# One output in each of five rounds made by ScalarE alone, lengths on the diagonal of the pooling weights, and a wide product for the coefficients

### What is the reference?

```python
def L0(y, zX, zY, zR):          # y: (2, 2048, 512)
    lap_x = left - 2.0 * y + right          # reflect at the edges, along the 512
    lap_y = above - 2.0 * y + below         # reflect at the edges, along the 2048
    return zX * lap_x + zY * lap_y + zR * y * (1.0 - y)

def L1(hidden, W1, b1, v, prompt_type_ids):
    scores = jnp.einsum('bsa,a->bs', jnp.tanh(hidden @ W1 + b1), v)
    mask = jnp.where(pt == 0, l <= j, jnp.where(pt == 1, l >= j, l != j))
    p = softmax(where(mask, scores, NEG_INF), axis=-1)
    cnt = sum(mask, axis=-1)
    return jnp.einsum('bjl,bld->bjd', p, hidden) / cnt[..., None]

x = x + L0(x, zX, zY, zR)
x = x + L1(x, W1, b1, v, type)
```

### What was edited?

Three things are done together. (1) The coefficients' three DMAs land in a zeroed strip of XT, and the matmul that spreads them over the partitions is 128 by 256 wide in place of 1 by 6; two small DMAs that nothing reads are added; the counts and the columns of ones are made by ScalarE instead of VectorE. (2) The lengths of a group are made of a product of totals into one row, a copy of that row by ScalarE into row 0 of e, and one triangular product; the totals stand where the lengths stood, the lengths one pooled product later. (3) For the fourth output of the groups 1 to 5 ScalarE makes the length without its row 0, GpSimd adds it times the identity to the pooling weights, so that the pooled product holds the tile itself times its length, and ScalarE alone writes the output as factor times the product.

```diff
+        def scaled(j):
+            return j % GB == GB - 1 and 1 <= j // GB < KG - 2
...
+            def total_as_row(k):
+                i = GB * k
+                act.wait_ge(s_tot, k + 1)
+                act.wait_ge(s_M, GB * k + GB)
+                nc.scalar.activation(e[0:1, i:i + GB], sps[0:1, LT + i:LT + i + GB], ACT.Copy).then_inc(s_row, 1)
...
+            def last_length(k):
+                i = GB * k + GB - 1
+                act.wait_ge(s_L, k + 1)
+                if k >= 2:
+                    act.wait_ge(s_diag, k - 1)
+                nc.scalar.activation(length[:, :], sps[:, LC + i:LC + i + 1], ACT.Copy,
+                                     scale=cnt0[:, 2 * k + 1:2 * k + 2]).then_inc(s_len, 1)
+
+            def output_scaled(j):
+                i = in_order(j)
+                act.wait_ge(s_U, j + 1)
+                act.wait_ge(s_f, j // GB + 1)
+                if j >= OS:
+                    act.wait_ge(s_store[j // 2 % 3], 16 * (j // OS))
+                nc.scalar.activation(outs[:, j % OS, :], bank(j), ACT.Copy, scale=fac[:, i:i + 1]).then_inc(s_oa, 1)
...
+            def counts():      # on ScalarE; was on VectorE
+                act.wait_ge(s_pat, 1)
+                nc.scalar.activation(cnt[:, 0:FULL + 1], cnti[:, 0:FULL + 1], ACT.Copy).then_inc(s_cnt, 1)
+                nc.scalar.activation(cnt0[:, :], cnti[:, 0:FULL], ACT.Copy).then_inc(s_cnt, 1)
+                ...
             squared_first()
+            counts()
...
             for k in range(1, KG):          # ScalarE
                 tanh(k)
+                total_as_row(k - 1)
                 ...
+                if scaled(j + 3):
+                    last_length(k - 1)
                 counted(k - 1)
                 ...
                     carry(j + 2)
                     carry(j + 3)
+                    if scaled(j + 3):
+                        output_scaled(j + 3)
...
+            def lengths_in(k):              # GpSimd
+                to = M4[:, k % 2, GB - 1, :]
+                pool.wait_ge(s_M, GB * k + GB)
+                pool.wait_ge(s_len, k)
+                link(pool.tensor_scalar(diag[:, :], ident[:, :], length[:, 0:1], None, ALU.mult))
+                pool.tensor_tensor(to, to, diag[:, :], ALU.add).then_inc(s_diag, 1)
...
             for k in range(1, KG):          # GpSimd
                 if 2 * k + 5 < PAIRS:
-                    local(2 * k + 5)
+                    left_right(2 * k + 5)
+                if scaled(GB * k - 1):
+                    lengths_in(k - 1)
+                if 2 * k + 5 < PAIRS:
+                    above_below(2 * k + 5)
                 sums(k)
...
             def middle(j):                  # VectorE
                 output(j)
-                output(j + 1)
+                if not scaled(j + 1):
+                    output(j + 1)
...
+            def totals(k):                  # TensorE
+                ...
+                mm(sps[0:1, LT + i:LT + i + GB], scl[:, 0:1], cs[:, :, 2 * k:2 * k + 2], start=True, stop=True).then_inc(s_tot, 1)
+
             def lengths(k):
+                pe.wait_ge(s_row, k + 1)
                 ...
-                mm(to, triC[:, 0, :], e[:, i:i + GB], start=True, stop=False)
-                mm(to, onesC[:, 0, :], cs[:, :, 2 * k:2 * k + 2], start=False, stop=True).then_inc(s_L, 1)
+                mm(to, maskT[:, 0, :], e[:, i:i + GB], start=True, stop=True).then_inc(s_L, 1)
...
-            warm(256)
+            warm(512)
             pe.wait_ge(s_one, 2)
             pe.wait_ge(s_small, 48)
-            mm(zall, unit, zrow[:, :, :], start=True, stop=True).then_inc(s_zall, 1)
-            warm(512)
+            mm(zwide, hTz[:, :], zrows, start=True, stop=True).then_inc(s_zall, 1)
+            warm(256, 256)
             stencil_first()
...
             for k in range(1, KG):          # TensorE
                 w1_product(k)
+                totals(k - 1)
                 ...
-                lengths(k - 1)
                 pooled(j)
+                lengths(k - 1)
...
-            lengths(KG - 1)
+            totals(KG - 1)
             for j in range(GB * (KG - 1), LAST):
+                if j == LAST - 2:
+                    lengths(KG - 1)
                 pooled(j)
```

More of the change, by code:

```diff
@@ L73, in build @@
         maskT = sb("maskT", [P, 2, P])
-        triC = sb("triC", [P, 2, P])
-        onesC = sb("onesC", [P, 3, P])
+        triC = sb("triC", [P, P])
+        onesC = sb("onesC", [P, 2, P])
         scl = sb("scl", [P, 2])
@@ L80, in build @@
         vb = sb("vb", [A, 2])
-        zrow = sb("zrow", [1, 3, NB])
         vabs = sb("vabs", [A, 1])
@@ L90, in build @@
         cnt = sb("cnt", [P, FULL + 2])
+        cnt0 = sb("cnt0", [P, FULL])
+        length = sb("length", [P, 1])
+        diag = sb("diag", [P, P])
         e = sb("e", [P, TILES])
@@ L129, in build @@
         unit = hTz[0:1, :]
+        zrows = XT[:, S // 2:S // 2 + 2 * P]
+        zrow = zrows[0:1, 0:3 * NB].rearrange("o (q n) -> o q n", n=NB)
         rows = M4[0:1, 1, 0:2, :]
         zall, col = sps[:, 256:262], sps[:, 268:270]
+        zwide = sps[:, 256:256 + 2 * P]
         total, tall = sps[:, 264:265], sps[:, 265:267]
+        LT = 272
         s_x = [[sem(f"s_x_slot{k}_{h}") for h in range(2)] for k in range(XS)]
@@ L137, in build @@
         s_edge = sem("s_edge")
+        s_touch = sem("s_touch")
         s_ti = sem("s_ti")
@@ L150, in build @@
         s_set = sem("s_set")
+        s_zset = sem("s_zset")
         s_z = sem("s_z")
@@ L157, in build @@
         s_scl = sem("s_scl")
+        s_cnt = sem("s_cnt")
         s_nscl = sem("s_nscl")
@@ L194, in build @@
         s_cs = sem("s_cs")
+        s_tot = sem("s_tot")
+        s_row = sem("s_row")
         s_L = sem("s_L")
@@ L205, in build @@
         s_o = sem("s_o")
+        s_len = sem("s_len")
+        s_diag = sem("s_diag")
+        s_oa = sem("s_oa")
         s_store = [sem(f"s_store{k}") for k in range(OS // 2)]
@@ L247, in scored, with by_scalar, by_vector @@
             return sps[:, 0:GB] if k == 0 else hps[:, 0:GB]
+        def scaled(j):
+            return j % GB == GB - 1 and 1 <= j // GB < KG - 2
+        def by_scalar(j):
+            return sum(scaled(q) for q in range(j + 1))
+        def by_vector(j):
+            return j + 1 - by_scalar(j)
         def carried(j):
@@ L315, in load @@
                 for h in (FIRST, 1 - FIRST):
+                    if p == 0 and h != FIRST:
+                        load_coefficients()
                     n, r = place(2 * p + h)
@@ L318, in load, with load_coefficients @@
                     sp.dma_start(to[up:P, h, :], x[n, r - 1 + up:r - 1 + P, :]).then_inc(done[h], 16)
+            def load_coefficients():
+                sp.wait_ge(s_zset, 1)
+                sp.dma_start(zrow[:, 1, :], zY.rearrange("(o n) -> o n", o=1)).then_inc(s_small, 16)
+                sp.dma_start(zrow[:, 2, :], zR.rearrange("(o n) -> o n", o=1)).then_inc(s_small, 16)
             def load_last():
@@ L340, in store @@
                 n, r = place(in_order(j))
-                sp.wait_ge(s_o, j + 2)
+                sp.wait_ge(s_o, by_vector(j + 1))
+                if by_scalar(j + 1) > 0:
+                    sp.wait_ge(s_oa, by_scalar(j + 1))
                 both = out[:, r:r + R, :].rearrange("n r d -> r n d")
@@ L346, in store_single @@
                 src, done = outs[:, j % OS, :], s_store[j // 2 % 3]
-                sp.wait_ge(s_o, TILES + 1 if j == LAST else j + 1)
+                sp.wait_ge(s_o, by_vector(LAST) + 1 if j == LAST else by_vector(j))
                 if j == LAST:
@@ L352, in store_single @@
                     sp.dma_start(out[n, r:r + R, :], src[1:R + 1, :]).then_inc(done, 16)
-            sp.dma_start(zrow[:, 1, :], zY.rearrange("(o n) -> o n", o=1)).then_inc(s_small, 16)
-            sp.dma_start(zrow[:, 2, :], zR.rearrange("(o n) -> o n", o=1)).then_inc(s_small, 16)
             load(0)
@@ L375, in _ @@
                 sp.wait_ge(s_store[q], stored(q))
+            sp.wait_ge(s_touch, 32)
         def x_there(eng, p, h):
@@ L384, in _ @@
         def _(act):
+            act.dma_start(XT[0:16, 0:A], x[1, 0:16, 0:A]).then_inc(s_touch, 16)
+            act.wait_ge(s_zset, 1)
             act.dma_start(zrow[:, 0, :], zX.rearrange("(o n) -> o n", o=1)).then_inc(s_small, 16)
@@ L388, in _ @@
                 act.dma_start(xin[at:at + 1, 0:NB, 0, :], x[:, row:row + 1, :].rearrange("n o d -> o n d")).then_inc(s_edge, 16)
+            act.dma_start(XT[0:16, A:2 * A], W1[0:16, :]).then_inc(s_touch, 16)
             act.dma_start(rows[:, 0, :], v.rearrange("(o a) -> o a", o=1)).then_inc(s_rows, 16)
@@ L522, in masks @@
                 act.wait_ge(s_mk, 1)
-                nc.scalar.activation(triC[:, :, :], maskT[:, :, :], ACT.Copy).then_inc(s_mk, 1)
+                nc.scalar.activation(triC[:, :], maskT[:, 1, :], ACT.Copy).then_inc(s_mk, 1)
                 act.wait_ge(s_mk, 2)
```

(72 more changed lines are left out.)

### Where does the old version spend its time?

One profiled execution on the slowest core, in us unless ns is written; L12 is line 12 of the kernel. 1 busy time (PEld: TensorE's weight loads), 2 busy tenths in 40 slices (PEclk: granted clock), 3 DMA queues, 4 the chain that ended last, 5 costly groups with the idle time before them and its releaser, 6 DMA issues. The chain is left out here.

```text
span 106.1 us, 1666 instructions
## 1 busy us (share of the span) xinstructions
PE 98.0 (92%) x414; PEld 58.7 (55%) x414; DVE 88.4 (83%) x124; ACT 81.1 (76%) x198; POOL 65.6 (62%) x63
## 2 busy tenths in 40 slices
PE   5999999989999999999999999998999899999910
PEld 2524495964784467466645674665466646664600
DVE  4799997998697888999999999999999993328850
ACT  0647987899978898988897699987978883598500
POOL 5669959699899999969796969794900100010000
PEclk9999999999999999999999999999999999999985
DMA  1979999999999999999999999860505052315782
GB/s 8 299 223 367 380 406 424 417 415 419 405 419 347 378 276 407 402 409 401 405 395 422 385 410 380 310 218 15 195 6 195 0 195 85 119 45 174 255 263 95
DMA packets 10136, 30.15 MB, mean 284 GB/s; under 512 B 709, under 2 KB 1223, under 8 KB 10125
## 3 DMA queue, kind: packets, MB, share of 16 engines
q1 hardware_dynamic: 10060, 29.96, 75.7%
q10 hardware_dynamic: 64, 0.07, 0.2%
HBM read 21.64 MB, written 8.39 MB: 283 GB/s over the span
## 5 line engine op out<-in xcount | busy, mean ns | idle before, releaser
L681 POOL TENSOR_TENSOR lr<-xin 128x1020 f32<-128x1020 f32 (+1 forms) x16 | 29.3, 1833 | 4.5 <-DMA xin<-in_x 4.5
L690 POOL TENSOR_TENSOR sq<-xin 128x1024 f32<-128x1024 f32 (+1 forms) x13 | 29.6, 2279 | 1.3 <-DMA xin<-in_x 1.3
L1176 PE MATMUL U<-X,M 128*128 128x512 f32 x60 | 29.4, 610 | 0.0
L1112 PE MATMUL hps<-x1T,W1s 128*128 128x512 f32 (+1 forms) x72 | 29.1, 547 | 0.0
L903 DVE SCALAR_TENSOR_TENSOR outs<-U,fac,X 128x512 f32<-128x512 f32 x30 | 21.6, 747 | 4.7 <-ACT X L499 3.7
L1112 PEld LDWEIGHTS hps<-x1T,W1s 128*128 128x128 f32 x72 | 13.2, 190 | 13.5 <-issue 10.8
L499 ACT ACTIVATE X<-U 1x512 f32<-1x512 f32 x29 | 16.6, 584 | 4.7 <-PE U L1176 4.5
L1099 PE MATMUL tps<-ident,X 128*128 128x128 f32 x132 | 17.7, 275 | 1.4 <-DVE X L850 1.1
L1099 PEld LDWEIGHTS tps<-ident,X 128*128 128x128 f32 x132 | 15.1, 142 | 6.8 <-issue 4.5
L437 ACT ACTIVATE x1T<-tps 128x512 f32<-128x512 f32 x33 | 17.8, 589 | 1.3 <-PE tps L1099 1.2
L850 DVE SCALAR_TENSOR_TENSOR X<-lr,z,xps 128x1024 f32<-128x1024 f32 (+1 forms) x13 | 16.1, 1239 | 0.4
(11 more groups left out here) (121 smaller groups left out, 93.4 us busy)
## 6 DMA issues: line engine op xcount, KB each, us to landing
xin<-in_x SPq DMA_DIRECT2D x11, 1536.0 KB, 10.4
out<-outs SPq DMA_DIRECT2D x14, 504.0 KB
xin<-in_x SPq DMA_DIRECT2D x5, 512.0 KB, 7.7
out<-outs SPq DMA_DIRECT2D x4, 252.0 KB
xin<-in_x SPq DMA_DIRECT2D x2, 256.0 KB, 3.2
xin<-in_x SPq DMA_DIRECT2D x2, 252.0 KB
xin<-in_x SPq DMA_DIRECT2D x4, 66.0 KB
W1s<-in_L_cond_W SPq DMA_DIRECT2D x1, 256.0 KB, 7.6
```

Of the source, the lines that this page charges most:

```text
L681: pool.tensor_tensor(to[:, :, 1:D - 1], src[:, :, 0:D - 2], src[:, :, 2:D], ALU.add).then_inc(s_lr, 1)
L690: pool.tensor_tensor(sq[:, p % 3, 0:w, :], x3[:, p % XS, 0:w, 0, :], x3[:, p % XS, 0:w, 2, :], ALU.add).then_inc(s_ud, 1)
L1112: last = mm(hps[:, part], W1s[:, c, :], x1T[:, k % 2, c, part], start=(c == 0), stop=(c == DC - 1))
L1176: mm(bank(j), M4[:, k % 2, i - GB * k, :], X1[:, i, :], start=True, stop=True).then_inc(s_U, 1)
```

### How fast was the old version?

| what | before |
|---|---|
| median of 3 runs | 108.11 us (107.7 to 108.16) |
| the profiled execution's own time | 107.82 us |
| its span | 106.1 us |
| PE busy | 98.0 us (92%) |
| DVE busy | 88.4 us (83%) |
| ACT busy | 81.1 us (76%) |
| POOL busy | 65.6 us (62%) |
| read and written | 21.64 MB, 8.39 MB |

### Faster or slower?

The kernel now needs 0.67% more time.

| what | before | after |
|---|---|---|
| median, 13 runs each | 107.95 us (107.43 to 108.37) | 108.91 us (108.03 to 110.64) |
| ratio after to before, 95% interval | | 1.0067 (1.0037 to 1.0096) |
| the profiled execution's own time | 107.82 us | 108.66 us |
| its span | 106.1 us | 106.9 us |
| PE, DVE, ACT, POOL busy | 98.0, 88.4, 81.1, 65.6 us | 98.5, 83.2, 85.9, 70.9 us |

The kernel became slower by 0.67%. Some executions take 1.5% or more over the fastest of the same kernel; every ratio and interval in this document leaves them out, the medians and ranges don't. VectorE lost 5.2 us of work, and ScalarE and GpSimd gained 4.8 and 5.3 us.

A forecast was written before the change was run, and what follows sets the result against it. The prediction took VectorE to pace the rounds, with every engine nearly full: 108.11 - 1.2 (rounds) + 0 (start) + 0.4 (end) = 107.3 us, range 105.9 to 108.8 us.

The forecast's parts named there:

- VectorE paces the rounds, so 0.25 us a round are gained: Middle rounds: one of four outputs leaves VectorE, 0.70 us each in five rounds; 5 x 0.25 = 1.2 us gained.
- this ring: Middle rounds: evict waits on ScalarE's 1.21 us product into xps, itself awaiting the previous evict; 1.40 us shrinks to about 1.25.
- ScalarE has room for 1 us a round: Middle rounds: ScalarE gets an output, a length and a row of totals, about 1 us; 0.63 us idle before its product.
- The prediction's way to slower: Rounds: ScalarE becomes longest, delays cost 0.2 us a round more than VectorE saves; 109.5 us. Slower by over 0.5%: chance 0.19.
- The start comes to zero: Start: any gain from moved counts is lost at 28.97 us, where VectorE waits 0.91 us for GpSimd; put at 0.
- The end costs 0.4 us: End: last lengths behind two pooled products move the multiply at 97.02 us to about 98.0; 0.4 us lost after absorbing waits.
- The signs of the sum: Whole kernel: 1.2 us gained in the rounds, 0 in the start, 0.4 us lost at the end.

### Why was the prediction wrong?

The prediction was 107.3 us, 0.8 us faster, in a range of 105.9 to 108.8 us; the kernel took 108.91 us and became slower by 0.67%. The main cause of the measured loss is the later coefficients: with their DMAs first and their product narrow again, without the zeroed strip and the two idle DMAs, and all else of the change kept, the kernel took 0.9975 of the time before instead of 1.0067, 1.0 us less. The second cause is a full queue on ScalarE in one round: with four small instructions moved behind the product that VectorE waits for, the kernel took 0.9998, 0.7 us less. Both together gave 0.9886, in four runs.

That is 1.2 us under the kernel before, so the change also has a gain in it, which the late coefficients hid. The traces put it to the counts, now made by ScalarE; no run moved them alone. With early coefficients VectorE begins the first evict at 6.79 or 6.81 us, where before it began at 7.72 us behind the counts. In the trace with both edits the last output starts 0.79 us earlier than before: 0.84 us are won up to the sixth pair's multiply, 0.21 us between the third reciprocal and the last pair, where before had a wait of 0.20 us, and 0.15 and 0.11 us are lost in between and at the end. Behind the last output it is 3.2 us instead of 3.8. The two small losses the traces put to the late lengths. In the changed kernel they are 0.10 us between 23 and 51 us (a delay of 0.58 us grows to 0.68 us) and 0.11 us at the end, and with all outputs back on VectorE they are 0.09 and 0.10 us, so they do not come from ScalarE's outputs; no run took the late lengths away alone.

**VectorE paces the rounds, so 0.25 us a round are gained: wrong, the gain is zero.** The prediction took the time from one reciprocal to the next, with VectorE 98% busy, as VectorE's. But where the fourth output was taken out, VectorE also stood in a ring through one pair of PSUM banks, and the ring took just as long: ScalarE's product into xps (1.21 us), then a multiply, an addition and the evict on VectorE (1.23, 1.29, 1.28 us), and only then may ScalarE write xps again. Two outputs of 1.40 us together had filled the ring's one gap on VectorE exactly. Before, from the start of an evict at 54.98 us to the next multiply at 57.58 us it was 2.60 us; after, with one output less in between, from 55.66 to 58.26 us it was 2.60 us too, and VectorE waited 0.66 us for ScalarE. The prediction had named this ring, but reckoned the gap as 1.25 us and the outputs as 1.40 us. The gap from the end of one evict to the next multiply is 57.58 - 54.98 - 1.28 = 1.32 us in both; the pair of outputs begins before the evict's row has ended (56.17 against 56.26 us), so that 1.40 us of outputs fit. Rounds took 10.57 us in both kernels (61.37 - 50.80 and 62.05 - 51.48), and still 10.57 us with all outputs back on VectorE. The 10.77 us of the round that was quoted had 0.20 us of a wait in it, for a reason of its own. VectorE does pace the other half of a round, by 0.2 us: there it makes the reciprocal and two outputs, and from one multiply to the next it is 5.39 us before (57.58 to 62.97 us) and 5.38 us after (58.26 to 63.64 us), against 5.2 us in the half with the ring. The change took nothing out of that half, so whether an output taken away there would win the 0.2 us no run shows.

What ScalarE's outputs do outside the rounds is open. With them on VectorE again the changed kernel took 1.0083 instead of 1.0067, and the kernel with both edits 0.9946 instead of 0.9886. The traces put this to the start, 0.54 and 0.65 us at the sixth pair's multiply, where the code is the same, and to the time behind the last output, 0.4 and 0.3 us; they do not show why it is so in both pairs of kernels.

**ScalarE has room for 1 us a round: true in four rounds, wrong in one.** The rounds are not alike: in the fourth ScalarE also makes the last pair's coefficients, four instructions in front of the product into xps that fill 66.27 to 67.20 us. Before, they had made VectorE wait only 0.20 us. With the output of 0.66 us ahead of them the product started at 68.37 us where VectorE had let the bank go at 67.5 us, and VectorE waited 1.43 us instead of 0.66. That is 0.77 us of wait more than in the other rounds, and 0.57 us more lost than before. It was in the trace of before (four small instructions from 65.02 us on), but the idle time of one round (0.63 us) was taken for that of all. The prediction's way to slower was this queue, spread at 0.2 us over five rounds; it came as a whole in one.

**The start comes to zero: wrong, it cost 0.6 us.** The prediction said that a shift in the start is lost at 28.97 us, where VectorE waited 0.91 us for GpSimd and GpSimd for x. VectorE's wait did shrink to 0.19 us, but TensorE had no such wait: its product with W1 began at 23.41 us before and at 23.99 us after, and from there on it is full. The shift went on through TensorE and came back to VectorE at 33.48 against 34.11 us. The rows of TensorE that say so were there before: 10.00 us busy in each 10 us from 24 to 44 us. An edit that moves the start the other way shows it as well: with early coefficients the first evict came at 6.79 us instead of 8.30, and 0.92 of these 1.51 us were still there at 68 us. In the three traces with early coefficients the sixth pair's multiply comes at 21.98, 22.42 and 22.63 us, in the three with late ones at 23.40, 23.44 and 23.94 us. The size of the delay was not worked out either: it is 1.62 us of later landing and 0.63 us of longer product, less the 1.66 us that the counts gave back on VectorE.

The DMAs of two coefficients now stand on their queue behind the first tile of x. The last of them had landed 1.3 us after its issue before (1.19 to 2.46 us) and took 2.4 us after (1.63 to 4.08 us). The Trainium skill, "DMA: Bandwidth & Descriptors", section "Queues, rings and completion order", says that each DMA engine takes the descriptors of a ring in order; the two landings agree with that.

**The end costs 0.4 us: right in kind, too large.** The prediction let the lengths behind two pooled products move one multiply by 1 us and lose 0.4 us of it. They cost 0.11 us: from the last pair's multiply to the last output it is 17.14 us before and 17.25 us after. The multiply of the counts did come later by 99.15 - 97.02 - 1.24 = 0.89 us beyond the shift, but three waits of VectorE behind it (0.26, 0.21 and 0.16 us) took up 0.63 us, and a gap of 0.20 us inside a pair of outputs went too (1.61 against 1.41 us).

The signs of the sum: 1.2 us gained became 0, 0 lost in the start became 0.6 us, ScalarE's queue added 0.6 us, and 0.4 us at the end became 0.1 us. That makes 1.3 us at the last output, and the profiled span grew by 0.8 us only: behind the last output it was 3.2 us instead of 3.8, which no step of the prediction has and no run explains.

### What carries over to other kernels?

A busy share of 98% does not say that an engine paces a loop: follow the one buffer that is passed around, add up what happens between two of its releases, and see whether the work to be taken out lies in that ring or beside it. Do this for each part of a round, as the ring may bind in one half and the engine in the other. A delay counts as absorbed only if every full engine has a wait ahead of it; here one engine's wait of 0.9 us hid that another had none. When work is moved to an engine with room on average, look at each round on its own, above all at the one that carries something extra.

### What did the runs show of the hardware that was not expected?

The first matmuls of the kernel run at about half the later speed, and for how long differs between executions of nearly equal kernels. The granted clock reads 1.00 (2.4 GHz) in every stretch of the first 10 us, yet a weight load takes 0.34 us at first and 0.19 us later, and such loads start 0.85 us apart at first (7.61, 8.46 and 9.31 us below) and 0.43 us apart later (8.52 and 8.95 us in the kernel before). A stretch of the changed kernel (busy us of PE, PEld, DVE, ACT and POOL, then granted clock, DMA share, GB/s) and its weight loads:

```profile
6.00:7.00 1.00, 1.00 (x4) 0.56 (x3) 0.93 (x4) 1.00 (x4) 0.69 (x1) 1.00 0.79 215
```

```profile
6.69 0.50 PEld L1180 LDWEIGHTS xps<-xin,tri 128*128 128x128 f32 x2 [0.44 <-DVE tri L905]
7.67 0.19 PEld L1180 LDWEIGHTS xps<-xin,tri 128*128 128x128 f32 x1 [0.48 <-issue]
```

and in the one with all outputs on VectorE, whose start is the same code:

```profile
7.61 0.34 PEld L1180 LDWEIGHTS xps<-xin,tri 128*128 128x128 f32 x1 [0.52 <-issue]
8.46 0.34 PEld L1180 LDWEIGHTS xps<-xin,tri 128*128 128x128 f32 x1 [0.52 <-issue]
9.31 0.24 PEld L1189 LDWEIGHTS U<-xin,tri 128*128 128x128 f32 x1 [0.52 <-issue]
9.79 0.19 PEld L1189 LDWEIGHTS U<-xin,tri 128*128 128x128 f32 x1 [0.24 <-issue]
```

The step came before 7.67 us in one and near 9.4 us in the other, and the sixth pair's multiply came at 23.40 and 23.94 us. That TensorE's slow phase at the start varies from run to run of one kernel is what the Trainium skill says, "TensorE: Matmul & The Clock Gate", section "What's actually happening". The traces here agree in that it differs, but each is of another kernel, so they do not show it within one. Half a microsecond of the start is thus perhaps not a property of the kernel, and a comparison of two kernels whose start hangs on TensorE needs the stretches of the trace beside the times.

GpSimd took 0.60 us to multiply a 128x128 tile by a column and 0.46 us to add two such tiles, 1.06 us a round; in the changed kernel's trace no engine waited for either.
